# Buckets of 116 nodes in a graph-attention kernel, with score and mask in one matmul a head

## What was changed

A bucket has 116 nodes, in lanes 12 to 127, so there are 108 buckets and 500 groups. Lanes 0 to 11 hold the bf16 pieces of the scores, so that one stationary matrix does both score and mask. The transposed one-hot is compared on VectorE from lane numbers that a DMA spreads over all partitions; for it, the table is read back once and its lanes are written densely. The message products that GpSimd made (a quarter of them) are ScalarE's. The accumulation is one product and one sum over four heads. The running maximum is held after the leaky ReLU, and the lookup reads the state directly. The loops over tiles go to 108, in 18 chunks of 6. The bias b2 is loaded after the rows are sent.

```diff
-NT = -(-N // P)
+NPIECE = 3 * HEADS
+LANE0 = NPIECE
+NODES = P - LANE0
+NT = -(-N // NODES)
-NG = (E + NT * (GE - 1)) // GE
+NG = -(-((E + NT * (GE - 1)) // GE) // GT) * GT
-RT = 7
+RT = 6
...
+            sp.dma_start(dense_r, table_part).then_inc(s_dense, 16)
...
+            def load_lanes(q, r):
+                _, _, g = at(q, r)
+                if later(q, g, 4):
+                    sp.wait_ge(s_turned, g - 3)
+                sp.dma_start(lanes_w[r], lanes_d[bass.ds(g * (GE // 2), GE // 2)].rearrange("(a e) -> a e", a=1).to_broadcast([P, GE // 2])).then_inc(s_lane[r], 16)
...
+            sp.wait_ge(s_lanes, 1)
+            sp.dma_start(lanes_d.rearrange("(p r) -> p r", p=NG // 4), dense_w).then_inc(s_lanesd, 16)
...
-            sp.dma_start(b2_s, b2.rearrange("(a e) d -> a (e d)", a=1).to_broadcast([P, EXPERTS * D])).then_inc(s_mw, 16)
             for j in range(RT):
                 sp.wait_ge(s_sent[j], 16 * TOPK * (NT // RT))
+            sp.dma_start(b2_s, b2.rearrange("(a e) d -> a (e d)", a=1).to_broadcast([P, EXPERTS * D])).then_inc(s_b2, 16)
...
+                if later(q, g, 4):
+                    pool.wait_ge(s_msga, g - 3)
+                    pool.sem_inc(s_poolpassed, 1)
                 for t in range(GT):
-                    if t == DT and later(q, g, 4):
-                        pool.wait_ge(s_msga, g - 3)
-                        pool.sem_inc(s_poolpassed, 1)
                     nc.gpsimd.indirect_dma_start(
...
-            def message(q, r, q4):
-
-                g = q4 * 4 + r
-                pool.wait_ge(s_ex, g + 1)
...
-                nc.gpsimd.tensor_tensor(m[:, :, 0:FEAT], hv, m[:, :, FEAT:HF1].to_broadcast([P, HEADS, FEAT]),
-                                        ALU.mult).then_inc(s_msg, 1)
...
             def turn(q, r):
                 q1, r1, g = at(q, r, 1)
-                pe.wait_ge(s_onehot, g + 1)
-                if later(q1, g, 1):
-                    pe.wait_ge(s_turned, g)
-                for t in range(GT):
-                    mm = nc.tensor.transpose(tps[:, t * P:(t + 1) * P], onehot[r1][:, t * P:(t + 1) * P], ident[:, :])
-                mm.then_inc(s_turnp, 1)
...
                 for t in range(GT):
-                    mm = nc.tensor.matmul(look_ps[r % 2][:, t * 2 * HEADS:(t + 1) * 2 * HEADS], turned[r % 2][:, t * P:(t + 1) * P],
-                                          look[r % 2], start=True, stop=True)
+                    mm = nc.tensor.matmul(look_ps[r % 2][:, t * 2 * HEADS:(t + 1) * 2 * HEADS], turned_tile(r, t),
+                                          state[:, bass.ds(b * 3 * HEADS + r % 2 * HEADS, 2 * HEADS)], start=True, stop=True)
                 mm.then_inc(s_q, 1)
+
+            def turned_tile(r, t):
+                return turned[r].rearrange("p (e t) -> p t e", t=GT)[:, t, :]
...
                 for h in (2 * half, 2 * half + 1):
-                    nc.tensor.matmul(zb[h], head_sel[:, h * P:(h + 1) * P], pieces_t[r1 % 2], start=True, stop=False)
-                    mm = nc.tensor.matmul(zb[h], big_ident[:, :], absent[r1 % 2], start=False, stop=True)
+                    mm = nc.tensor.matmul(zb[h], zsel[:, h * P:(h + 1) * P], high[r1], start=True, stop=True)
                 mm.then_inc(s_z, 1)
...
-                    act.wait_ge(s_turnp, g + 1)
-                    nc.scalar.activation(absent[r1 % 2], tps[:, :], ACT.Copy, bias=-1.0).then_inc(s_absent, 1)
+                    act.wait_ge(s_turned, g + 1)
                     act.wait_ge(s_piecep, g + 1)
-                    nc.scalar.activation(pieces_t[r1 % 2], pps[0:NPIECE, 0:GE], ACT.Copy).then_inc(s_piecet, 1)
-                    nc.scalar.activation(turned[r1 % 2], tps[:, :], ACT.Copy).then_inc(s_turned, 1)
+                    nc.scalar.activation(high[r1][0:NPIECE, :].rearrange("p (e t) -> p t e", t=GT),
+                                         pps[0:NPIECE, 0:GE].rearrange("p (t e) -> p t e", t=GT), ACT.Copy).then_inc(s_piecet, 1)
...
-                    for t in range(DT, GT):
+                    for t in range(GT):
...
+            def turn_lanes(q, r):
+
+                q1, r1, g = at(q, r, 2)
+                dve.wait_ge(s_lane[r1], q1 * 16 + 16)
+                if later(q1, g, 4):
+                    dve.wait_ge(s_q, g - 3)
+                v.tensor_scalar(turned[r1], lanes_b[r1], iota_lane[:, :], None, ALU.is_equal).then_inc(s_turned, 1)
...
+                v.tensor_tensor(lsum, l, gmax, ALU.add).then_inc(s_upd, 1)
...
+                v.scalar_tensor_tensor(lrel, lsum, SLOPE, lsum, ALU.mult, ALU.max).then_inc(s_upd, 1)
...
-                v.tensor_tensor(lk[:, 0:HEADS], l, zero_c, ALU.add).then_inc(s_upd, 1)
...
-                v.tensor_tensor(mr, mr, gmax, ALU.max).then_inc(s_upd, 1)
...
+                v.tensor_tensor(m_new, m_old, lrel, ALU.max).then_inc(s_look, 1)
...
-                v.tensor_tensor(me, lk[:, HEADS:2 * HEADS], zero_c, ALU.add).then_inc(s_upd, 1)
...
-                for h in range(HEADS):
-                    a = acc[:, bass.ds(b * SUMS + h * HF1, HF1)]
-                    ins = v.scalar_tensor_tensor(a, a, fade_x[r3][:, h:h + 1],
-                                                 sums_ps[r3 % 2][:, h * HF1:(h + 1) * HF1], ALU.mult, ALU.add)
...
+                v.tensor_tensor(heads, heads, fade_x[r3].unsqueeze(2).to_broadcast([P, HEADS, HF1]), ALU.mult).then_inc(s_mul, 1)
...
+                v.tensor_tensor(a, a, sums_ps[r3 % 2][:, 0:SUMS], ALU.add).then_inc(s_acc, 1)
```

More of the change, by code:

```diff
@@ L38 @@
 BLOCKS = [96, 192, 480, 800]
-UB = 7
-NPIECE = 3 * HEADS
+UB = 9
+DIV_MUL, DIV_SHIFT = 565, 16
+NO_BUCKET = 120
 ROW = D + HEADS + NPIECE // 2
-BIG = float(2.0 ** 99)
+BIG = float(2.0 ** 64)
 SLOPE, EPS, TINY = 0.2, 1e-5, 1e-16
@@ L47 @@
 NP = NT // 2
-RT = 7
+RT = 6
 NC = NT // RT
+HROWS = -(-N // P) * P
+NROW = ET * P + (NT * TOPK + 4) * 32
 JUNK = (C - CFULL) * P
 NO_LANE = 255
-XPARTS = [0, 25, 50, 74, NT - 1]
-assert NP * 2 == NT and NP % 2 and NC * RT == NT and NC % 2 == 0
+XPARTS = [0, 27, 54, 81, NT - 1]
+assert NP * 2 == NT and NP % 2 == 0 and NC * RT == NT and NC % 2 == 0
 assert sum(BLOCKS) == C and NT % UB == 0 and NG % 4 == 0 and all(b % (2 * CHUNK) == 0 for b in BLOCKS)
+assert all((n * DIV_MUL) >> DIV_SHIFT == n // NODES for n in range(N)) and N * DIV_MUL < 2 ** 24
+assert NT <= (NO_BUCKET * NODES * DIV_MUL) >> DIV_SHIFT < 256 and NT % 4 == 0
 def gnn_moe(nc, x, src, dst, W, a_l, a_r, gamma, beta, Wr, br, W1, b1, W2, b2, out):
-    hrows = nc.dram_tensor("hrows", [NT * P, ROW], F32, kind="Internal").ap()
+    hrows = nc.dram_tensor("hrows", [HROWS, ROW], F32, kind="Internal").ap()
     table = nc.dram_tensor("table", [P * TT + JUNK, 2], I32, kind="Internal").ap()
-    routed_x = nc.dram_tensor("routed_x", [ET * P, D], F32, kind="Internal").ap()
+    lanes_d = nc.dram_tensor("lanes_d", [NG * GE // 2], F32, kind="Internal").ap()
+    routed_x = nc.dram_tensor("routed_x", [NROW, D], F32, kind="Internal").ap()
     routed_y = nc.dram_tensor("routed_y", [ET * P, D], F32, kind="Internal").ap()
-    table_lanes = table[0:P * TT, :].rearrange("(p t) w -> p (t w)", p=P)
+    table_part = table[0:P * TT, :].rearrange("(p r) w -> p (r w)", p=NG // 4)
     with ExitStack() as ctx:
@@ L125, in gnn_moe @@
         ones_row = big.carve(max(BLOCKS), BF16)
-        rows_at = big.at
+        empty = big.carve(2 * TT, I32)
+        empty_v = empty.rearrange("p (t w) -> p t w", w=2)
+        bucket_of = big.carve(NG, I32, lanes=1)
+        edge_end = big.at - NG
+        prod = big.carve(4 * D)
+        big.at = 0
+        dense_r = big.carve(2 * 4 * GE, I32, lanes=NG // 4)
+        dense_w = big.carve(2 * GE, lanes=NG // 4)
+        dense_l = dense_w.bitcast(BF16)
         rows = [big.carve(GT * ROW) for _ in range(4)]
         recs = [big.carve(2 * GT, I32) for _ in range(4)]
-        big.at = rows_at
-        empty = big.carve(2 * TT, I32)
-        empty_v = empty.rearrange("p (t w) -> p t w", w=2)
+        lanes_w = [big.carve(GE // 2) for _ in range(4)]
+        lanes_b = [w.bitcast(BF16) for w in lanes_w]
+        msg = [big.carve(GT * SUMS) for _ in range(2)]
+        assert big.at <= edge_end
         big.at = 0
@@ L148, in gnn_moe @@
         past = ring.carve(NG, lanes=NT)
-        head_rows = ring.carve(HEADS * P, lanes=NPIECE)
+        zsel_f = ring.carve(HEADS * P)
+        zero_row = ring.carve(D)
+        dummy = ring.carve(ROW, lanes=HROWS - N)
         stage_pos = [ring.carve(CHUNK, I32) for _ in range(2)]
@@ L162, in gnn_moe @@
         onehot = [ring.carve(GE) for _ in range(4)]
[L163 to L166, removed]
+        turned = [ring.carve(GE) for _ in range(4)]
+        high = [t.bitcast(BF16).rearrange("p (e w) -> p e w", w=2)[:, :, 1] for t in turned]
         gmax = ring.carve(HEADS)
         lsum = ring.carve(HEADS)
-        look = [ring.carve(2 * HEADS) for _ in range(2)]
+        lrel = ring.carve(HEADS)
         fade = [ring.carve(HEADS) for _ in range(4)]
@@ L178, in gnn_moe @@
```

(111 more changed lines are left out.)

177 lines of the change are left out of this document (83 added, 94 removed).

## The computation

```python
# layer 1, x is (12500, 256), 4 heads of 64 features
h = (layernorm(x) @ W).reshape(N, 4, 64)
h_l, h_r = (a_l * h).sum(-1), (a_r * h).sum(-1)
e = leaky_relu(h_l[src] + h_r[dst], 0.2)          # (E, 4)
ex = exp(e - segment_max(e, src)[src])
att = ex / max(segment_sum(ex, src)[src], 1e-16)
x = x + segment_sum(att[:, :, None] * h[dst], src).reshape(N, 256)
# layer 2
xn = layernorm(layernorm(x)) * gamma + beta
w = softmax over the two largest of xn @ Wr + br
x = x + sum over those two experts of w * (gelu(xn @ W1[e] + b1[e]) @ W2[e] + b2[e])
```

## The kernel as it stood

| what | before |
|---|---|
| time, median of 3 runs | 7341.76 us (7337.72 to 7346.23) |
| span of the profiled execution | 7336.9 us |
| busy: PE, PEld, DVE, ACT, POOL | 4404.6, 3025.4, 4195.1, 2862.1, 4350.0 us |
| scatters, L469: 1568 on POOL | 1637.7 us busy, mean 1044 ns |
| gathers, L488: 1952 on POOL | 1967.0 us busy, mean 1008 ns |
| products row by weight, L847: 5856 on ACT | 1442.6 us busy |
| copies of the transposed one-hot, L837 (and L840): 488 each on ACT | 597 ns mean for L837 |
| maxima, L1182: 976 on DVE | 1146.6 us busy, mean 1216 ns |

### Profiler output for the unedited kernel

How to read it: one execution, slowest core, us unless ns; L and a number is a source line. 1 busy time by engine, 2 the same in 40 slices (tenths; PEclk the granted TensorE clock), 3 DMA queues, 4 the chain that set the end, 5 groups by cost and what they waited for, 6 DMA issues and landing times.

```text
span 7336.9 us, 114922 instructions
## 1 busy us (share of the span) xinstructions
PE 4404.6 (60%) x22088; PEld 3025.4 (41%) x22089; DVE 4195.1 (57%) x11374; ACT 2862.1 (39%) x10063; POOL 4350.0 (59%) x4426
## 2 busy tenths in 40 slices
PE   0000053000000799999999999999999560599950
PEld 0000031000000466666666666666666360599950
DVE  9999953000000577777777777777777742233233
ACT  0000021000000466666666666666666410355530
POOL 0388777777777666666666666666666507300027
PEclk9999997555555788888888888888888755799985
DMA  7000011000000233333333333333357602222235
GB/s 237 1 2 2 2 46 31 2 2 2 2 2 2 64 81 80 80 80 80 80 81 81 79 79 80 79 81 79 81 78 79 138 24 97 81 70 71 70 99 152
DMA packets 411709, 468.79 MB, mean 64 GB/s; under 512 B 201530, under 2 KB 334134, under 8 KB 411430
## 3 DMA queue, kind: packets, MB, share of 16 engines
q0 software_dynamic: 162688, 318.90, 19.5%
q1 hardware_dynamic: 234886, 136.30, 6.3%
q10 hardware_dynamic: 14112, 13.35, 0.5%
HBM read 357.25 MB, written 108.57 MB: 63 GB/s over the span
## 4 chain that ended last, share of the span: by engine, by line
POOL 39%; PE 32%; issue 22%; DVE 3%; DMA 2%; ACT 1%; DVEq 1%; POOLq 1%; SPq 0%; ACTq 0%
POOL table L469 20%; POOL big L488 13%; PE sums_ps L671 7%; PE zps L750 5%; PE sums_ps L769 5%; PE zps L660 4%; PE zps L659 4%; POOL ring L563 2%; PE sums_ps L646 2%; POOL ring L498 2%; PE tps L628 2%; POOL routed_x L543 1%; PE pps L635 1%; PE zps L711 1%; DMA big<-hrows,big 1%
## 5 line engine op out<-in xcount | busy, mean ns | idle before, releaser
L488 POOL DMA_INDIRECT big<-hrows,big x1952 | 1967.0, 1008 | 1067.5 <-issue 516.4
L469 POOL DMA_INDIRECT table<-ring x1568 | 1637.7, 1044 | 778.4 <-issue 494.1
L847 ACT ACTIVATE ring<-big,ring 128x64 f32<-128x64 f32 x5856 | 1442.6, 332 | 0.1
L671 PE MATMUL sums_ps<-ring 128*128 128x260 f32 x3904 | 1187.3, 455 | 2.1 <-ACT ring L847 1.3
L1171 DVE TENSOR_TENSOR ring<-iota_free,big 128x512 f32<-128x512 f32 x488 | 345.6, 708 | 1467.0 <-DMA big<-table 1197.6
L1182 DVE TENSOR_REDUCE ring<-zps 128x2 f32<-128x1024 f32 x976 | 1146.6, 1216 | 47.5 <-issue 34.3
L628 PE MATMUL tps<-ident,ring 128*128 128x128 f32 x1952 | 399.2, 343 | 1228.3 <-DVE ring L1171 1228.3
L837 ACT ACTIVATE ring<-tps 128x512 bf16<-128x512 f32 x488 | 291.3, 597 | 1697.4 <-PE tps L628 1697.4
L671 PEld LDWEIGHTS sums_ps<-ring 128*128 128x128 f32 x3904 | 844.3, 229 | 222.9 <-issue 51.9
L628 PEld LDWEIGHTS tps<-ident,ring 128*128 128x128 f32 x1952 | 319.8, 176 | 1287.4 <-issue 1263.9
L660 PE MATMUL zps<-ring,big_ident 128*128 128x512 bf16 x1952 | 802.3, 411 | 0.0
(11 more groups left out here) (191 smaller groups left out, 5779.8 us busy)
## 6 DMA issues: line engine op xcount, KB each, us to landing
big<-hrows,big POOLq DMA_INDIRECT x1952
routed_x<-zero_row SPq DMA_DIRECT2D x1, 25984.0 KB, 83.9
ring<-routed_x SPq DMA_DIRECT2D x203, 128.0 KB, 2.1
routed_y<-ring SPq DMA_DIRECT2D x203, 128.0 KB, 1.7
table<-ring POOLq DMA_INDIRECT x1568
hrows<-ring ACTq DMA_DIRECT2D x98, 133.0 KB
out_dram<-ring SPq DMA_DIRECT2D x97, 128.0 KB, 2.6
ring<-in_x_dram SPq DMA_DIRECT2D x13, 896.0 KB, 4.8
```

Source lines behind the costliest of these rows:

```text
L469: nc.gpsimd.indirect_dma_start(table, bass.IndirectOffsetOnAxis(stage_pos[s][:, c:c + 1], 0), stage_rec[s][:, 2 * c:2 * c + 2], None).then ...
L488: nc.gpsimd.indirect_dma_start(rows[r][:, t * ROW:(t + 1) * ROW], None, hrows, bass.IndirectOffsetOnAxis(recs[r][:, 2 * t + 1:2 * t + 2], ...
L671: mm = nc.tensor.matmul(sums_ps[r2 % 2][:, 0:SUMS], onehot[r2][:, t * P:(t + 1) * P], msg[r2 % 2][:, t * SUMS:(t + 1) * SUMS], start=(t == ...
L847: ins = nc.scalar.activation(msg[r1 % 2][:, a:a + FEAT], rows[r1][:, t * ROW + h * FEAT:t * ROW + (h + 1) * FEAT], ACT.Copy, scale=msg[r1 ...
```

## On the chip

New time over old: 1.0749, so slower.

The changed kernel takes 7892.42 us (7888.1 to 7894.55), the kernel before 7339.74 us on the same chip: a ratio of 1.0749, 95% interval 1.0733 to 1.0764. A gain of about 5% was forecast; it is 7.5% slower.

What follows compares the result with a forecast made beforehand. GpSimd was to bound the edge stage at about 5.75 us a group: 500 groups, 2875 us, 495 us less. With 140 us more for work by tile, that gave about 6990 us; predicted 7000 us, between 6840 and 7210.

Steps and rivals of the forecast that it cites:

- ScalarE stays below 5 us a group: Edge stage: ScalarE gains four products of 0.25 us, loses two copies of 0.6 us, and stays below 5 us.
- GpSimd would set the pace at 5.75 us: Edge stage: GpSimd, without the message product, sets the pace at about 5.75 us a group with contention; 500 groups cost 2875 us.
- TensorE is left with 4.4 us: Edge stage: without the second score matmul (1.64 us) and the transposes (0.82 us), TensorE has about 4.4 us a group.
- The way to a slower kernel that was named: Edge stage: TensorE's clock falls from 0.87 towards 0.5, about 7 us a group, 7610 us; slower given 0.07.
- Costs that go by tile: Outside the edge stage: 108 buckets instead of 98 lengthen the work that goes by tile, 140 us in all.
- the lanes made dense: Before the edge loop: reading the lanes back and making them dense adds about 15 us.
- the tail: End of the kernel: fetch and mixing grow by a tenth of 337 us, about 35 us.
- The stretch with the later bias load: The later bias load adds 10 us.
- the start: Ahead of the first scatter: the counting for more buckets adds about 30 us.
- the stretch from the edge stage to the last send: After the edge stage: normalizing, logits and sending for more buckets add about 50 us.

## Afterwards

### Why the forecast of a faster kernel was wrong

**The main cause.** The changed kernel takes 7892.42 us against 7339.74, and 337 of the 556 us between the two profiled spans arise in the edge stage. There the work runs in a closed loop: ScalarE's copy of the score pieces, its 16 products, GpSimd's four gathers, which wait for the last of those products to free the rows, the landing of the gathered rows, TensorE's transposes of the pieces, and the copy again. A turn near 4000 us took 14.08 us and served two groups, 7.04 us each, where a group had taken 6.9. Two things that the change brought made the turn long: the piece copy, 2438 ns instead of 578, since it now writes in steps of 16 bytes, and the single wait of all four gathers for all products. Beside the loop stands a path of nearly the same length, TensorE's own sequence, made longer by lookups that read their weights in 16-byte steps. With only the copy's writes put in 4-byte steps the kernel took 7687.9 us. With contiguous lookup weights as well it took 7564.79, and the edge stage 3390.3 us against 3374.3 before the change: these two account for nearly all of the 337 us. With the gathers also waiting tile by tile the kernel took 7254.42 us, 1.3% faster than before the change, and the edge stage 3074.9: that wait kept the forecast gain away.

**"ScalarE stays below 5 us a group" was the term that failed.** The forecast counted four more products and two copies less, and took the piece copy to be as long as before, though the diff gives it a transposed access pattern. From 3000 to 4500 us ScalarE was busy 1276.38 of 1500 us, 6.2 us in a group of 7.23. The copy took 1.86 us more than the forecast gave it, more than the whole excess over 5 us. The Trainium skill says in SBUF — State Buffer, under Door 1: The DMA port swizzle, that SBUF has lines of 16 bytes and each access that crosses to a new one pays. The trace agrees: 2438 ns with a 16-byte step, 731 with 4 bytes, with the same half-word writes.

**"GpSimd would set the pace at 5.75 us" failed as an ordering.** The forecast added up each engine's work and took the largest. GpSimd's own work did fall, but it then waited 186.1 of 600 us for ScalarE's products. In the kernel before, GpSimd made the products of the first tile itself and so could gather that tile while ScalarE was still at work on the others. The change took that away with the product. With fast copy, contiguous lookups and the waits split by tile the group took 5.95 us, near the forecast's 5.75, but not for its reason: between 4000 and 4030 us that kernel's chain of waits goes through VectorE and TensorE and holds no gather. So the closeness of the two numbers is luck.

**"TensorE is left with 4.4 us" was too low.** The second score matmul and the transposes did go, yet from 3000 to 4500 us TensorE was busy 1311.40 of 1500 us, 6.3 us a group. The lookups read their weights in 16-byte steps: a load took 327 ns, 206 once contiguous, and the lookup 160.9 us in 83 groups, 1.94 us a group. Before, it took 83.0 us in 87 groups, 0.95. The products with the one-hot became longer too, 251.0 us in 83 groups against 213.5 in 87, at a granted clock of 0.81 instead of 0.87. Making the lookups contiguous gained only 19 us while the copy was slow, and 123 us behind the faster copy.

**The way to a slower kernel that was named was not the main one.** It had TensorE's granted clock fall as its work thins out, to 7 us a group and 7610 us. The clock did fall, to 0.81, and the group did take 7.2 us. But the low clock came and went with the waits: with only the copy's write order changed, and TensorE's work the same, it stood at 0.88 and the group took 6.85 us; with fast copy and contiguous lookups but the loop still closed it stood at 0.82, and at 0.87 once the waits were split by tile. How much of the 7.2 us the clock made by itself no run separates.

**Costs that go by tile were forecast at 140 us; outside the edge stage 218 us came.** About right were the lanes made dense (16.1 us, 15 forecast) and the tail (34.1, 35 forecast), the tail in part by luck: the forecast was a tenth of the last 337 us, of which fetch and mix had 254.4. The stretch with the later bias load grew by 5.7 us (10 forecast), and the scatters by 14.4, for which there was no term. Too low was the start, 46.6 us instead of 30. Ten more counts of 1.84 us make 18 us, and two 128x128 compares on VectorE took 18.36 us each side by side, where one had taken 0.165. They ended, within 0.2 us, with a 22.9 us memset of 12 partitions on GpSimd. Two rows of the kernel after (start, length), then the compare before (shortest, median, longest ns):

```profile
2.35 22.91 POOL L497 MEMSET acc<- 12x27392 f32 x1
7.00 18.36 DVE L971 TENSOR_SCALAR ident<-iota_free,iota_lane 128x128 f32<-128x128 f32 x1
```

```profile
L949 DVE TENSOR_SCALAR ident<-iota_free,iota_lane x1: 165/165/165, 6.5 to 6.5; 128x128 f32<-128x128 f32 x1
```

The Trainium skill says in SBUF — State Buffer, under Who interferes with whom, that VectorE in a two-port mode and GpSimd lock each other out for a whole instruction; the trace fits, as both compares end with the memset, at 25.3 to 25.4 us. No run without the memset was made.

Too low also was the stretch from the edge stage to the last send, 101.6 us instead of 50. The reload of x into 116 partitions took 11.2 us for 696 KB, and GpSimd's sums waited 103.4 us for it, against 30.9 before; in two parts, 112 and 4 partitions, the stage of the sums went from 152.2 to 104.7 us. The Trainium skill says in DMA: Bandwidth & Descriptors, under Why a DMA increments its semaphore by 16 and not by 1, that a DMA is spread over the largest number of engines up to 16 that divides the slowest dimension of both its sides. By that rule, as an estimate, 116 partitions get 4 engines and 112 get 16. The trace fits: from 6290 to 6340 us, within that stage, the 16 DMA engines were busy for a share of 0.27 with the reload in one part and 0.49 in two. Two equal parts were not tried, so the gain may in part come from having two DMAs.

### What to carry to other kernels

A stage of several engines has two limits: the busiest engine, and the longest closed loop of waits over its buffers divided by the groups that one turn serves; a change that frees a buffer later lengthens the second even where it shortens every engine. When an operation keeps its shape and gets a rearranged access pattern, its old duration is not a price for it: look at the step between consecutive words, here on writes of ScalarE and on weight loads alike. And a new partition count, here 116 for 128, has to be priced at each DMA that takes it.

### What was not expected of the hardware

- ScalarE's 12x512 copy from PSUM took 578 ns with contiguous bf16 writes, 731 ns with 4-byte steps and 2438 ns with 16-byte steps. The weight load of a 128x128 f32 tile in the lookup took 206 ns contiguous and 327 ns with 16-byte steps.
- From about 5600 us on, the loop of the changed kernel became longer, with more time to the landing of a gather: 2.82 us in the turn from 4002 us on, 5.76 us in one near the end. These two pieces are from its chain of waits near 6050 us:

```profile
6044.80 5.21 DMA big<-hrows,big
...
6061.39 5.76 DMA big<-hrows,big
```

  The group took 8.0 us there (25 maxima, two a group, in 100 us). The last groups have no edges, and all their gathers fetch the same row; that this is what makes them slow was not tried.
- Two small compares on VectorE took 18 us each and ended together with one memset on GpSimd that touched only 12 partitions.
